# TensorE's instruction stream aligned once in each span

**Trace summary.** How to read it: one execution, slowest core, us unless ns; L and a number is a source line. 1 busy time by engine, 2 the same in 40 slices (tenths; PEclk the granted TensorE clock), 3 DMA queues, 4 the chain that set the end, 5 groups by cost and what they waited for, 6 DMA issues and landing times.

```text
span 2286.6 us, 82010 instructions
## 1 busy us (share of the span) xinstructions
PE 2122.0 (93%) x36464; PEld 1089.5 (48%) x36592; DVE 1947.2 (85%) x3591; ACT 987.0 (43%) x2525; POOL 267.4 (12%) x519
## 2 busy tenths in 40 slices
PE   2889999999999999999999999999999999999996
PEld 1445454554545455454544545445444444445453
DVE  8988989889898988888878888887888878898886
ACT  4652534435353443535335353342534425354442
POOL 2101011020101102011010101101011020110200
PEclk9999999999999999999999999999999999999998
DMA  7001111001111100111100111001111001111000
GB/s 262 20 3 21 38 21 39 17 7 39 21 38 21 39 12 12 39 21 38 21 11 30 21 38 21 29 12 21 38 22 39 7 16 38 21 38 22 11 12 20
DMA packets 89951, 68.47 MB, mean 30 GB/s; under 512 B 68480, under 2 KB 68480, under 8 KB 89600
## 3 DMA queue, kind: packets, MB, share of 16 engines
q1 hardware_dynamic: 88880, 63.20, 9.7%
q10 hardware_dynamic: 720, 0.03, 0.0%
HBM read 30.72 MB, written 16.78 MB: 21 GB/s over the span
## 4 chain that ended last, share of the span: by engine, by line
PE 84%; DVE 10%; issue 4%; DMA 1%; ACT 0%; SPq 0%; DVEq 0%
PE D L456 25%; PE D L446 23%; PE D L519 13%; PE T L371 12%; PE D L387 7%; PE T L363 4%; DVE state L1386 1%; DVE f_lo L1218 1%; DVE stats L917 1%; DMA qt<-in_L_attn_Wq_dram 1%; DVE outer_v L1232 1%; DVE outer_p L1382 1%; DVE at L1239 1%; DVE at L920 0%; DVE kq L1254 0%
## 5 line engine op out<-in xcount | busy, mean ns | idle before, releaser
L456 PE MATMUL D<-xt,wgu 128*128 128x512 f16 x3072 | 689.4, 380 | 15.9 <-ACT sg L739 6.7
L446 PE MATMUL D<-xt,w_hi 128*128 128x512 f16 x1664 | 493.5, 383 | 26.0 <-DVE w_lo L1004 24.1
L456 PEld LDWEIGHTS D<-xt,wgu 128*128 128x128 f16 x3072 | 291.0, 98 | 365.0 <-issue 10.6
L519 PE MATMUL D<-wd,f_hi 128*128 128x512 bf16 x752 | 286.1, 380 | 17.8 <-issue 15.4
L446 PE MATMUL D<-xt,w_lo 128*128 128x512 f16 x768 | 294.5, 384 | 0.2 <-issue 0.2
L1232 DVE TENSOR_TENSOR outer_v<-mt,at 128x62 f32<-128x62 f32 (+15 forms) x496 | 260.2, 525 | 13.6
L1239 DVE TENSOR_TENSOR at<-at,outer_v 128x62 f32<-128x62 f32 (+15 forms) x496 | 260.9, 526 | 11.8
L446 PEld LDWEIGHTS D<-xt,w_hi 128*128 128x128 f16 x1664 | 160.1, 99 | 217.7 <-issue 33.9
L794 ACT ACTIVATE qt<-T 64x128 f32<-64x128 f32 (+1 forms) x384 | 104.7, 273 | 355.9 <-DVE outer_p L1382 352.9
L519 PE MATMUL D<-wd,f_lo 128*128 128x512 bf16 x656 | 248.6, 379 | 0.8
L729 ACT ACTIVATE kpv<-kpv,rk 128x32 f32<-128x32 f32 x1024 | 231.1, 308 | 35.1 <-DVE kpv L1096 35.1
(11 more groups left out here) (175 smaller groups left out, 2783.1 us busy)
## 6 DMA issues: line engine op xcount, KB each, us to landing
xs<-_attn_hidden_states_dram SPq DMA_DIRECT2D x32, 512.0 KB, 3.4
out_dram<-xs SPq DMA_DIRECT2D x32, 512.0 KB, 3.0
fuse<-in_L_ffn_gate_w_dram SPq DMA_DIRECT2D x2, 768.0 KB, 9.0
xs<-in_L_ffn_up_w_dram SPq DMA_DIRECT2D x2, 768.0 KB, 9.0
f_hi<-in_L_ffn_down_w_dram SPq DMA_DIRECT2D x2, 768.0 KB, 10.4
f_lo<-in_L_ffn_down_w_dram SPq DMA_DIRECT2D x2, 768.0 KB, 12.0
kpv<-in_L_attn_Wk_dram SPq DMA_DIRECT2D x1, 1024.0 KB, 11.5
qt<-in_L_attn_Wq_dram SPq DMA_DIRECT2D x1, 1024.0 KB, 13.7
```

The costliest lines, as they stand in the source:

```text
L446: last = nc.tensor.matmul(D[bank][:, :], w[:, k, cols], xp[:, k, :], start=n == 0, stop=n == len(products) - 1)
L456: last = nc.tensor.matmul(D[bank][:, :], wgu[:, n // 2, c:c + P], (xt_hi, xt_lo)[n % 2][:, n // 2, :], start=n == 0, stop=n == 2 * KT_ - 1)
L519: last = nc.tensor.matmul(D[bank][:, :], (f_hi, f_lo)[n % 2][:, ic, j * P:(j + 1) * P], wd[:, ic, :], start=n == 0, stop=n == 2 * IC - 1)
```

**Starting point.**

- time, median of 3: 2281.74 us
- the profiled execution's own time: 2288.38 us
- its span: 2286.6 us
- PE busy: 2122.0 us (93%), 36464 matmuls
- PEld busy: 1089.5 us (48%), 36592 weight loads
- DVE busy: 1947.2 us (85%)
- ACT busy: 987.0 us (43%)
- chain that ended last, by engine: PE 84%, DVE 10%, issue 4%, DMA 1%
- PE L371 waited for issue: 34.3 us in 40 gaps, longest 3.7
- granted TensorE clock, mean: 0.992

**Task.**

```python
def step(S, inp):                        # over 4096 positions, for each batch and head
    qt, kt, vt, bt = inp
    v_pred = jnp.einsum('bhk,bhkv->bhv', kt, S)
    delta = (vt - v_pred) * bt[..., None]
    S = S + kt[..., None] * delta[:, :, None, :]
    return (S, jnp.einsum('bhk,bhkv->bhv', qt, S))

def attn(x, Wq, Wk, Wv, Wb, o_norm_weight, Wo):
    q, k, v = x @ Wq, x @ Wk, silu(x @ Wv)
    q, k = l2n(q) * dh ** (-0.5), l2n(k)             # by head
    beta = sigmoid(x @ Wb)
    o = _delta_rule(q, k, v, beta)
    o = o * rsqrt(mean(o * o, -1) + EPS) * o_norm_weight
    return o.reshape(b, l, d) @ Wo

def ffn(x, gate_w, up_w, down_w, gate_scale, up_scale, down_scale):
    # each weight is rounded to float8_e4m3fn and back, each product scaled
    fuse = silu(x @ gate_w * gate_scale) * (x @ up_w * up_scale)
    return fuse @ down_w * down_scale

xn = layernorm(x)
return x + attn(xn, ...) + ffn(xn, ...)
```

**Patch.**

```diff
+FETCH_SLOTS, SPAN_SLOT, PADDING = 256, 249, 15
 FILL_UW, FILL_CHAIN = 8, 7
...
                     for half in range(EARLY_HALVES):
                         gate_up(half)
+                        if half == 8 and not opening:
+                            pe.addr_align(FETCH_SLOTS, offset=SPAN_SLOT, max_nops=PADDING)
```

**Forecast.** TensorE was taken to set the pace, 93% busy and carrying 84% of the chain that ended last. Removing the slow stretch's excess gave 2281.7 - 35 = 2247 us, range 2240 to 2264 us.

**After the run.** Change in run time: -1.6%.

The changed kernel takes 2245.28 us, median of four runs (2242.15 to 2247.97), against 2281.52 us: a ratio of 0.9836 with an interval of 0.9812 to 0.986. The prediction was 2247 us.

What follows compares the result with a forecast made beforehand.

Steps and rivals of the forecast that it cites:

- the eight slow steps: Between gate and up starts of successive spans: eight take 139.4 us each against 135.0 us, an excess of 35 us.
- The border reading: Fourth gram block: gaps of about 2 us are instruction packet borders drifting 14 instructions, 7 matmuls, a span; no-operations end it.
- The place: Fourth gram block: the held border leaves about 90 matmuls, 8 beyond a measured quick one, so spans take about 135 us.
- The price of the no-operations: About 14 a span, standing among large matmuls, should cost under 0.1 us a span.
- The way to slower: Untried place has gaps too: all 15 spans take 139.4 us, about 2313 us; chance of slower 0.06.

**Why the prediction was right.**

**The main cause.** TensorE's program is loaded in packets of 256 instructions. In the kernel before, a span has 14 instructions fewer than 18 packets, so the border between packets moves 14 instructions through the program from span to span. In eight steps of fourteen it lay late in a block of small products, or just behind one, and TensorE then mostly stood still there for about 2 us, waiting for nothing but issue. The change holds the border where it does not. The proof is the run with the same directive and another offset, which held the border before the last 19 of the 128 matmuls of the last gram block: a gap there in each of 14 spans, 140.1 us a span in place of 134.5 us, and 2326.0 us in place of 2245.3 us, where the kernel before took 2281.5 us.

- **The size.** The forecast was the excess of the eight slow steps, 8 x 4.4 = 35 us off 2282 us. The medians lie 36.2 us apart. It could be taken from the trace of before alone because the same work stood there fourteen times, six times quick and eight times slow. That the forecast of 2247 us came within 2 us of the median is in part luck: the 35 us were read from an execution of 2288.4 us, 7 us above the median of before, and taken off that median. The two profiled executions lie 44 us apart, as the quick steps too were longer in that one (135.0 us against 134.5 in the changed kernel).
- **The border reading.** That a gap of 2 us was a packet border, and that it drifted by 7 matmuls with their weight loads a span, was inferred from three gaps and 288 packets. This held: TensorE went on 2.3 to 2.9 us after an instruction packet had started, in all 41 gaps of over 1 us in or just behind that block, in the traces of eight kernels; the directive put exactly 14 no-operations into each of 15 spans, 210 instructions in all; a drift halved to 7 put the first gap into the last span, behind 91 matmuls; and a drift of 17 the other way made the gap move backwards.
- **The place, where a step was wrong.** The forecast said that the held border would leave about 90 of the 128 matmuls of the last gram block (the fourth block of small products in a span), an untried place 8 beyond a measured one. It had counted back from the directive over the block, but the no-operations stand behind that block, so the block sees the border 14 instructions later: about 83 left, the place of the kernel's second span, already measured as quick. In the run with the border held at the slow place (offset 122 in place of 249) that count gives 19 matmuls left and the forecast's own way gives 26; 19 was measured. The slip cost nothing here because both places are quick. Near the edge, at 88 of 128 matmuls, 7 matmuls decide.
- **The price of the no-operations.** Under 0.1 us a span was forecast. The trace has the 14 of a span 71 ns apart, 1.0 us together, among large matmuls. In span 1 they lie from 255.5 to 256.4 us, and TensorE's matmuls run on there without a gap, from 254.8 to 262.3 us. The steps came out at 134.5 us, shorter than the quick ones of before (135.0 us), so no price can be seen.
- **Not only the gap.** Of the excess the forecast named only the gaps. Part of it is the clock: behind three of the gaps the next 43 large matmuls took 11.0 us in place of 9.4 us, at a granted clock of 0.63 over 4 us in the one measured, which is 5 of the 35 us. Another 10.5 us lie in the small blocks behind gate and up, where the trace has gaps of 1.2 to 2.0 us in the last four of the eight slow steps. Both were inside the measured 4.4 us a span, so the sum stayed right.
- **The way to slower** did not come about, but it is real. The forecast gave it 2313 us, fifteen spans with 4.4 us more each. Held at a bad place the kernel takes 2326 us, fourteen spans with 5.6 us more each: there the gap stands in every span, and 1.4 of the 5.6 us lie in the chain steps.

The Trainium skill says in "Runtime: NRT & Kernel Launch", section "Instruction fetch mechanics", that instructions are refilled in blocks of 256 and that crossing a block border is mostly hidden. By that rule the change would be worth nothing. The trace agrees on the blocks (4.72 MB in 288 packets is 16.4 KB each) and on the hiding among large matmuls: 144 gate and up matmuls with their weight loads are more than one packet, and they took 31.08 us in every span, wherever the border lay. Late in a block of small products it does not agree: there 256 instructions pass in 1.4 us, and in the kernel before a border left a gap of 1.7 to 2.2 us. The measurement decides.

What stays open is why a border in the first two thirds of a small block is served in time and a later one is not. In the slow case of before an instruction packet starts inside the block, 0.4 to 0.6 us ahead of the gap; in the quick case of the changed kernel it starts at the end of the block or behind it. But in the run that held the border 39 instructions earlier than the change does (offset 32, 2250.4 us) it starts inside the block too, 1.0 to 1.2 us after the block's start, and no gap follows. So the start of that packet does not by itself tell the slow case from the quick one. What holds back the request was not tried.

**What to carry to other kernels.**

When a program written out in full repeats the same stage, set the starts of that stage beside each other: equal work with unequal steps, with a gap "issue" that moves by a fixed number of instructions, points to the instruction stream and not to data. Then hold the packet border away from runs of very short instructions, and count its place as the code behind the padding and ahead of it sees it. An alignment without a choice of place can make it worse (here 2326 us against 2282 us), and one alone at the start does not last (2281 us).

**What was not expected of the hardware.**

- A gap of about 2 us in a block of small products can be followed by TensorE's lower clock. With the border held at the slow place, in one span (stretch, length, PE, PEld, DVE, ACT, POOL, PEclk, DMA share, GB/s):

```profile
500.00:505.00 5.00, 3.22 (x134) 1.94 (x134) 1.41 (x4) 0.60 (x1) 0.00 (x0) 1.00 0.01 3
505.00:509.00 4.00, 4.00 (x29) 1.55 (x21) 3.39 (x7) 0.45 (x1) 0.00 (x0) 0.58 0.02 4
```

  PE was busy for 3.22 us of the first 5, and the clock then was 0.58 of full over 4 us. It happened in 9 of the 14 spans with that gap, and the length of the gap does not tell them apart: it was 1.8 us here and in spans where the clock stayed up. The large matmuls up to the output projection took 10.86 us there against 9.39 us.
- The cost of a border has a sharp edge: behind 81 of 128 matmuls there was no gap, behind 89 one of 1.9 us, and behind 88 a gap in the kernel before and, by the count, none with the directive in one span alone or with half the drift.
- Empty no-operations written in the kernel left no trace in the loaded program (82010 instructions with 7 a span written in and without), while those of the directive were executed.
